# Half of the attention features normalised as features by queries, with the sums spread by transfers

## What was changed

Groups 0 and 1 of each batch entry are no longer turned. A transfer takes the four rows of sums out of the copied result and lays them over 128 partitions, 32 each; VectorE inverts them there; a second transfer stores them in DRAM; four more read them back, each broadcast to the 16 feature rows of one head; VectorE multiplies the whole 128x1024 result by them, and four transfers pack the 4 x 16 rows into `attn_t0`, which is the first operand half of the output projection. Groups 2 and 3 keep the old way. The result buffer becomes two, used by turns; `attn` is half as wide, so that only eight pieces are turned back. The broadcast sums use the memory of `turned`, a buffer of the rotary embedding. The calls on the queue of SyncE stand ahead of and behind the rows of maxima of groups 2 and 3.

```diff
@@ -112,6 +112,10 @@
 OT_UNIT, SPLIT_UNIT = 3, 6
 
 
+DIRECT = 2
+RECIP_UNIT, TIMES_UNIT = 3, 8
+
+
 def shares(total, weights):
 
     sums = [sum(weights[:i]) for i in range(len(weights) + 1)]
...
@@ -204,12 +208,22 @@
         w0_diff = bits[:, 14 * F:18 * F].bitcast(F16).rearrange("p (c n) -> p c n", c=NC)
         k2_u8 = bits[:, 12 * F:14 * F].rearrange("p (c n) -> p c n", c=8)
         o_t = sb("o_t", [P, S], F32)
-        attn = sb("attn", [P, T, D], F32)
-        attn_t = region[:, 0:NC * S].rearrange("p (c n) -> p c n", c=NC)
+        attn = sb("attn", [P, T, P], F32)
+        attn_t0 = sb("attn_t0", [P, S], F32)
+        attn_t1 = region[:, 0:S]
+        attn_t = (attn_t0, attn_t1)
+
+
+        o_second = sb("o_second", [P, S], F32)
+        o_bufs = (o_t, o_second)
+        o_scaled = sb("o_scaled", [P, S], F32)
+        recip_rows = turned
+        sums = sb("sums", [P, S // 32], F32)
+        sums_inv = sb("sums_inv", [P, S // 32], F32)
 
 
         attn_flat = attn[:, :, :].rearrange("p t d -> p (t d)")
-        turn_bufs = ((swapped, turned, rest), (attn_flat[:, 0:S], attn_flat[:, S:2 * S], o_t[:, :]))
+        turn_bufs = ((swapped, turned, rest), (attn_flat, attn_t0[:, :], o_t[:, :]))
         x1_hi = sb("x1_hi", [P, NC, S], F16)
         x1_lo = sb("x1_lo", [P, NC, S], F16)
         y = sb("y", [P, 4, D], F32)
...
@@ -376,6 +391,31 @@
                 for r in range(3):
                     sp.dma_start(q_st[KR + r:KR + r + 1, STACK_OF[g], :, :].rearrange("p j (t n) -> p (j t) n", n=P),
                                  m_parts[:, r, :]).then_inc(m_rows, 16)
+
+            def load_sums(b, g):
+
+                sp.wait_ge(o_copied, b * 8 + 2 * g + 2)
+                sp.sem_inc(sp_passed, 1)
+                sp.dma_start(sums[:, :], o_bufs[g % 2][HD:P:32, :].rearrange("p (c n) -> p c n", n=32)).then_inc(sums_in, 16)
+
+            def spread_inverses(b, g):
+
+                sp.wait_ge(recip_done, b * 4 + g + 1)
+                sp.sem_inc(sp_passed, 1)
+                sp.dma_start(sums_hbm[g].rearrange("j (c n) -> (j c) n", n=32), sums_inv[:, :]).then_inc(inv_stored, 16)
+                sp.wait_ge(inv_stored, (b * DIRECT + g + 1) * 16)
+                sp.sem_inc(sp_passed, 1)
+                for j in range(HG):
+                    sp.dma_start(recip_rows[32 * j:32 * j + HD, :], sums_hbm[g, j].partition_broadcast(HD))\
+                        .then_inc(inv_in, 16)
+
+            def pack(b, g):
+
+                sp.wait_ge(normed, b * 4 + g + 1)
+                sp.sem_inc(sp_passed, 1)
+                for j in range(HG):
+                    sp.dma_start(attn_t0[HD * (HG * g + j):HD * (HG * g + j + 1), :],
+                                 o_scaled[32 * j:32 * j + HD, :]).then_inc(packed, 16)
 
             def load_x(b):
 
@@ -416,8 +456,14 @@
                 stack(b, 3)
                 if not last:
                     load_xt(b + 1, f)
+                load_sums(b, 0)
+                spread_inverses(b, 0)
                 max_rows(b, 2)
+                pack(b, 0)
+                load_sums(b, 1)
+                spread_inverses(b, 1)
                 max_rows(b, 3)
+                pack(b, 1)
                 if not last:
                     store_parts(b + 1, 0)
                     store_parts(b + 1, 1)
@@ -634,7 +680,7 @@
                 pe.wait_ge(o_copied, b * 8 + 2 * g + 2)
                 q = 4 if g < G - 1 else 2
                 for t in range(T):
-                    mm = turn(psum[:, q + t // 4, (t % 4) * P:(t % 4 + 1) * P], o_t[:, t * P:(t + 1) * P])
+                    mm = turn(psum[:, q + t // 4, (t % 4) * P:(t % 4 + 1) * P], o_bufs[g % 2][:, t * P:(t + 1) * P])
                 mm.then_inc(ot_mm, 1)
 
             def attention(b, f, steps, last):
@@ -643,7 +689,7 @@
                 for g in range(G):
                     for u in range(NU):
                         n = (MX_AT if f is not None else MX_AT_FIRST)[NU * g + u]
-                        ot = u == OT_UNIT and g > 0
+                        ot = u == OT_UNIT and g > DIRECT
                         if g == G - 1 and u == 0 and not last:
 
                             project_qk(b + 1, 0, 0)
@@ -653,9 +699,7 @@
                             scores_t(b, f, g, u, 0)
 
 
-                        after_ot = u == OT_UNIT + 1 and 0 < g < G - 1
-                        places = 2 if after_ot else 4
-                        share = [0] * (4 - places) + [spread(n, i, places) for i in range(places)]
+                        share = [spread(n, i, 4) for i in range(4)]
                         take(steps, share[0])
                         if not early:
                             scores_t(b, f, g, u, 1)
@@ -673,8 +717,6 @@
                             if g == G - 1 and not last:
                                 pe.wait_ge(cos_done, (b + 1) * 4 + 1)
                             turn_o(b, g - 1)
-                        if after_ot:
-                            pe.wait_ge(normed, b * 4 + g)
                         take(steps, share[2])
                         take(product, 1)
                         take(steps, share[3])
@@ -703,10 +745,8 @@
 
                     if h == 1 and not last:
                         pe.wait_ge(v_copied, (b + 1) * 2 + 2)
-                    for c in range(NC):
-                        for t in range(4):
-                            mm = turn(psum[:, 2 - 2 * h + c, t * P:(t + 1) * P],
-                                      attn[:, 4 * h + t, c * P:(c + 1) * P])
+                    for t in range(4):
+                        mm = turn(psum[:, 2 - 2 * h, t * P:(t + 1) * P], attn[:, 4 * h + t, :])
                     mm.then_inc(at_mm, 1)
                 if not last:
                     pe.wait_ge(cos_done, (b + 1) * 4 + 2)
@@ -714,12 +754,13 @@
                     pe.wait_ge(wo_in, 16)
                 pe.wait_ge(mx_read, b * MXB + MXB)
                 pe.wait_ge(o_copied, b * 8 + 8)
+                pe.wait_ge(packed, (b + 1) * DIRECT * HG * 16)
                 for t in range(T):
                     if t % 4 == 0:
                         pe.wait_ge(at_copied, b * 2 + t // 4 + 1)
                     for c in range(NC):
                         mm = pe.matmul(psum[:, 4 + t // 2, (t % 2) * D:(t % 2 + 1) * D],
-                                       attn_t[:, c, t * P:(t + 1) * P], w_o[:, c, :],
+                                       attn_t[c][:, t * P:(t + 1) * P], w_o[:, c, :],
                                        start=(c == 0), stop=(c == NC - 1), skip_group_check=True)
                     mm.then_inc(wo_mm, 1)
 
@@ -808,9 +849,11 @@
             def copy_o(b, g, h):
 
                 act.wait_ge(pv_done, b * 36 + NU * g + (5 if h == 0 else NU))
-                if g > 0:
-                    act.wait_ge(ot_mm, b * 4 + g)
-                act.activation(o_t[:, h * BANK:(h + 1) * BANK], psum[:, 6 + h, :], ACT.Copy).then_inc(o_copied, 1)
+                if g >= DIRECT:
+                    act.wait_ge(normed, b * 4 + g - DIRECT + 1)
+                elif not first(b):
+                    act.wait_ge(ot_mm, (b - 1) * (G - DIRECT) + g + 1)
+                act.activation(o_bufs[g % 2][:, h * BANK:(h + 1) * BANK], psum[:, 6 + h, :], ACT.Copy).then_inc(o_copied, 1)
 
             def attention(b, last):
                 for g in range(G):
@@ -827,7 +870,7 @@
                     copy_v(b + 1, 1)
                 for h in range(2):
                     act.wait_ge(at_mm, b * 2 + h + 1)
-                    act.activation(attn_t[:, :, h * BANK:(h + 1) * BANK], psum[:, 2 - 2 * h:4 - 2 * h, :], ACT.Copy)\
+                    act.activation(attn_t1[:, h * BANK:(h + 1) * BANK], psum[:, 2 - 2 * h, :], ACT.Copy)\
                         .then_inc(at_copied, 1)
 
             def mlp_weights():
@@ -962,6 +1005,8 @@
                 yield
                 if n or not first(b):
                     dve.wait_ge(parts_done if n == 0 else rest_done, b * 4 + n)
+                if n == 0 and not first(b):
+                    dve.wait_ge(normed, b * 4 - 2)
                 dve.tensor_tensor(turned, ps, cos_sb[:, :], ALU.mult).then_inc(cos_done, 1)
                 yield
                 dve.wait_ge(cos_done, b * 4 + n + 1)
@@ -1152,17 +1197,33 @@
 
                 q = 4 if g < G - 1 else 2
                 o = psum[:, q:q + 2, :].rearrange("p b (t j d) -> p (b t) j d", t=4, j=HG)
-                dve.wait_ge(ot_mm, b * 4 + g + 1)
+                dve.wait_ge(ot_mm, b * (G - DIRECT) + g - DIRECT + 1)
                 if g or not first(b):
                     dve.wait_ge(normed, b * 4 + g)
                 dve.reciprocal(recip[:, :, :], o[:, :, :, HD]).then_inc(recip_done, 1)
                 dve.wait_ge(recip_done, b * 4 + g + 1)
-                if g == 0 and not first(b):
+                if g == DIRECT and not first(b):
                     dve.wait_ge(at_mm, b * 2)
-                dst = attn[:, :, HG * HD * g:HG * HD * (g + 1)].rearrange("p t (j d) -> p t j d", j=HG)
```

(29 more changed lines are left out.)

## What the kernel has to compute

```python
q, k = rope(heads(x @ wq)), rope(heads(x @ wk))      # 16 heads x 16 features
v = heads(x @ wv)
scores = where(causal, q @ k.T / sqrt(16), -inf)
o = softmax(scores, axis=-1) @ v                     # per head
x = layernorm(x + concat(o) @ wo)
h = relu(s0 * concat(x, -x) @ pm(k0)) * 2            # pm: True -> 1, False -> -1
h = relu(s1 * h @ pm(k1)) * 2
x = layernorm(x + s2 * h @ pm(k2))
```

## Where the time went without the edit

| | before |
|---|---|
| median of 3 runs | 1885.2 us (1879.8 to 1887.2) |
| profiled execution, its own time | 1887.88 us |
| its span | 1886.2 us |
| TensorE busy | 1797.6 us (95%) |
| VectorE busy | 1402.3 us (74%) |
| ScalarE busy | 837.4 us (44%) |
| GpSimd busy | 358.4 us (19%) |
| granted TensorE clock, mean | 0.981 |

### Profiler output for the unedited kernel

How to read it: one execution, slowest core, us unless ns; L and a number is a source line. 1 busy time by engine, 2 the same in 40 slices (tenths; PEclk the granted TensorE clock), 3 DMA queues, 4 the chain that set the end, 5 groups by cost and what they waited for, 6 DMA issues and landing times.

```text
span 1886.2 us, 45836 instructions
## 1 busy us (share of the span) xinstructions
PE 1797.6 (95%) x19137; PEld 953.8 (51%) x19137; DVE 1402.3 (74%) x4347; ACT 837.4 (44%) x984; POOL 358.4 (19%) x358
## 2 busy tenths in 40 slices
PE   6799999999999999999999999999999999999898
PEld 3344655445554545545455455454555445554454
DVE  6876698857988489865897759986698856988234
ACT  1556322763247522564315742277322763237521
POOL 5213020222112220112201212022120231112100
PEclk8699999999999999999999999999999999999999
DMA  8421440224302433205232063121540214401000
GB/s 234 99 60 34 126 101 13 70 51 118 92 24 59 102 90 79 62 11 139 56 76 70 3 157 76 38 70 24 136 101 13 70 40 119 101 13 48 2 1 23
DMA packets 63150, 132.06 MB, mean 70 GB/s; under 512 B 10912, under 2 KB 30112, under 8 KB 56992
## 3 DMA queue, kind: packets, MB, share of 16 engines
q1 hardware_dynamic: 62944, 129.13, 27.2%
HBM read 69.60 MB, written 57.15 MB: 67 GB/s over the span
## 4 chain that ended last, share of the span: by engine, by line
PE 71%; DVE 11%; issue 6%; ACT 5%; DMA 3%; POOL 2%; SPq 1%; POOLq 0%; DVEq 0%; ACTq 0%
PE psum L550 21%; PE psum L520 18%; PE psum L622 9%; PE psum L509 6%; PE psum L536 6%; ACT region L805 4%; PE psum L474 4%; DVE mx L1117 3%; PE psum L451 3%; PE psum L440 3%; DMA k_st<-scratch 2%; PE psum L721 2%; DVE mx L1113 2%; DVE dump L1121 1%; POOL rstd L900 1%
## 5 line engine op out<-in xcount | busy, mean ns | idle before, releaser
L805 ACT ACTIVATE region<-psum 128x1024 f32<-128x1024 f32 x576 | 557.2, 1026 | 268.8 <-PE psum L550 268.3
L1117 DVE TENSOR_REDUCE mx<-psum 128x1 f32<-128x512 f32 (+2 forms) x1120 | 574.4, 525 | 97.1 <-PE psum L550 90.0
L520 PE MATMUL psum<-region,w 128*128 128x512 f16 x2048 | 519.8, 378 | 0.0
L550 PE MATMUL psum<-k_st,q_st 96*32 96x512 bf16 (+7 forms) x3768 | 456.3, 333 | 34.8 <-DVE mx L1113 7.9
L798 ACT ACTIVATE region<-psum 128x512 f16<-128x512 f32 x256 | 152.9, 597 | 556.8 <-PE psum L520 444.7
L550 PE MATMUL psum<-q_st,k_st 99*32 99x512 bf16 (+4 forms) x5976 | 326.8, 328 | 22.6 <-ACT region L805 11.0
L622 PE MATMUL psum<-region,v_all 128*32 128x256 f32 (+3 forms) x4096 | 321.6, 409 | 4.3 <-issue 2.2
L909 POOL TENSOR_SCALAR_AFFINE_SELECT region<-region 128x512 f32<-128x512 f32 x256 | 170.2, 684 | 742.9 <-ACT region L805 741.9
L520 PEld LDWEIGHTS psum<-region,w 128*128 128x128 f16 x2048 | 195.1, 97 | 213.4
L550 PEld LDWEIGHTS psum<-k_st,q_st 96*32 96x32 bf16 (+1 forms) x3768 | 151.9, 96 | 268.3 <-DVE mx L1121 57.1
L1121 DVE CUSTOM_DVE_ANT_0 dump<-psum,tri_sb 128x128 bf16<-128x128 f32 x896 | 235.6, 281 | 0.0
(11 more groups left out here) (94 smaller groups left out, 1254.3 us busy)
## 6 DMA issues: line engine op xcount, KB each, us to landing
scratch<-parts SPq DMA_DIRECT2D x62, 384.0 KB, 4.4
q_st<-scratch SPq DMA_DIRECT2D x31, 768.0 KB, 7.2
k_st<-scratch SPq DMA_DIRECT2D x31, 768.0 KB, 8.4
scratch<-parts SPq DMA_DIRECT2D x62, 256.0 KB, 4.5
region<-in_xt SPq DMA_DIRECT2D x8, 1024.0 KB, 11.6
x_res<-in_x SPq DMA_DIRECT2D x8, 1024.0 KB, 9.7
out<-y SPq DMA_DIRECT2D x16, 512.0 KB, 2.9
scratch<-parts SPq DMA_DIRECT2D x62, 128.0 KB, 4.3
```

The costliest lines, as they stand in the source:

```text
L520: mm = pe.matmul(psum[:, q, :], w1[:, c, o * P:(o + 1) * P], a[:, c, :], start=(c == 0 and i == 0), stop=(c == 7 and i == 1), skip_group_c ...
L550: mm = pe.matmul(psum[i:i + columns[0], bank, col:col + n], weights[..., at + i:at + i + columns[0]], moving, start=start, stop=stop, skip ...
L805: act.activation(probs[:, U % RING, 2 * h:2 * h + 2, :], psum[:, 2 * h:2 * h + 2, :], ACT.Exp, scale=SCALE).then_inc(exp_done, 1)
L1117: op = dve.tensor_reduce(mx[:, g % 2, j, t, a // BANK:a // BANK + 1], psum[:, bank, col:col + wide], AX.X, ALU.max)
```

## Expected

TensorE was taken to set the pace in the attention stage, with VectorE nearly full later. The terms, 17.6 + 5 + 8 - 7 = 23.6 us off 1885.2, gave about 1862 us, range 1848 to 1878.

## On the chip

Faster: a run takes 1.3% less time than it did.

| | before | after |
|---|---|---|
| median of 4 runs | 1882.58 us (1879.80 to 1887.20) | 1858.45 us (1856.52 to 1865.09) |
| ratio after / before | | 0.9873, 95% interval 0.9847 to 0.9899 |
| profiled execution, its span | 1886.2 us | 1854.8 us |
| TensorE busy | 1797.6 us | 1768.1 us |
| VectorE busy | 1402.3 us | 1406.4 us |

The kernel is 24.1 us faster, against 23.6 us forecast (1862 us).

A forecast was written before the change was run, and what follows sets the result against it.

The forecast's parts named there:

- The turns are on the path, 17.6 us: Attention stage: half of 256 turns of the result (35.3 us) removed from TensorE, all of their time on the path.
- Their waits, 8 us: Around the removed turns: weight loads waiting for maxima, maxima waiting for normalisation; 8 us counted for 16 of 32 turns.
- VectorE's wait for the turns mostly goes: On VectorE: the 3.1 us it sat waiting for the turns (78.0 over 25 waits) mostly goes.
- The multiply of group 0 gives back 7 us: Unit 8 of group 1, VectorE full: the added 128x1024 multiply can return up to 10 us; 7 us counted.
- The output projection, 5 us of 9.1: Half of 128 turns of `attn` removed, 9.1 us; the second half of those turns waits for v's copy, so 5 us.
- The transfers fit in: Sums, store and broadcast, about 2 to 4 us each, fit into five units, some 18 us, between reciprocal and multiply.
- The strongest way to the other side: Sums land late behind x's 1 MB load, maxima queue behind broadcasts; each batch loses 4 us: about 1895 us; slower 0.07.

## Looking back

### Why the sum held, and which terms were off

Measured: 24.1 us off 1882.6 us (ratio 0.9873, 0.9847 to 0.9899), forecast 23.6 us. The main cause is shown: groups 0 and 1 of each batch entry are no longer turned by TensorE, and what was arranged around these turns is gone too. The times below are taken between ScalarE's copies of finished groups, which repeat to 0.01 us from entry to entry where the turn of group 1 and the multiply of group 0 fall. The stretch around each group-1 turn went from 18.95 to 16.98 us, the one around each group-0 turn by 0.8 us in the mean (from 14.20 to 14.71 us to 13.20 to 14.20 us). Against it stands one price, 0.81 us per batch entry for one VectorE multiply.

- **The turns are on the path, 17.6 us.** Right in kind, too large in size. With only one piece of each turn left in the old kernel and everything around it kept, the kernel took 1870.4 us, ratio 0.9924, 14.3 us less (11.5 to 17.2). By the repeated stretches, each group-0 turn then gives 0.7 to 0.8 us and each group-1 turn 0.64 us, 11 us in all. Not all of the busy time of the removed matmuls came back as time.
- **Their waits, 8 us.** Right in kind, too small. With no turn, but the two waits and the places of the maxima put back, the kernel took 1869.9 us (ratio 0.9905), and the stretch of group 1 rose from 16.98 to 18.30 us: 1.32 us for each entry, some 10 us in eight, and nothing for group 0 but 0.9 us in the first entry. I had counted these as waits alone. The trace of that run shows VectorE idle for 2.42 us instead of 0.86 ahead of the first maximum of the unit behind the turn, since that unit's maxima are packed into its second half; the change's spreading them over four places is likely the larger part, but waits and places were not run apart. The step that failed is the split of this gain: I took the busy time of the turns at full price and overlooked the regrouping. The two errors have opposite signs, but cancel only in part: 6.6 us too much for the turns, 2 to 3 us too little for what stood around them.
- **VectorE's wait for the turns mostly goes.** Right for the turns removed: 78.0 us in 25 waits became 45.3 us in nine, all for turns of groups 2 and 3.
- **The multiply of group 0 gives back 7 us.** Right. It cost 0.81 us in each of seven entries and 0.56 us in the first, 6.2 us. With it cut to 16 columns the stretch that holds it went from 5.86 to 5.05 us and the kernel took 1854.4 us. Moved whole to a unit without maxima it cost nothing, and the kernel took 1853.1 us (ratio 0.9819).
- **The output projection, 5 us of 9.1.** Right in kind; measured some 3.8 us: with the full turning of `attn` put back, each entry was 0.42 us longer and the end of the run 0.9 us, of which the last is the less certain. The forecast held that the turns ahead of the second copy of v are hidden by the wait for that copy; this wait of TensorE went from 1.7 to 4.8 us in the whole run.
- **The transfers fit in.** Right. With all of them left out, and the reciprocal and both multiplies as good as gone, the kernel took 1854.6 us (ratio 0.9840), as with the multiply of group 0 cut to 16 columns (0.9846). The 16 KB store lands in 1.4 us, a 64 KB broadcast in 2.4 us. In the Trainium skill, the page "DMA: Bandwidth & Descriptors" puts the fixed part of a transfer on the path of gpsimd at about 2.0 us (section "Anatomy of one DMA — SWDGE (gpsimd) path"). The transfers here are issued by SyncE: the store as a whole lands sooner than that, the broadcast a little later, and the measured times decide.
- **The strongest way to the other side**, late sums and maxima queued behind the broadcasts, did not happen: VectorE waited 6.1 us in the whole run for the sums.

The terms by these stretches: 8 x 0.8 (mean) for the turns of group 0 with what stood around them, 7 x 1.97 + 1.57 for those of group 1, 3.8 for the projection, less 6.2 for the multiply, give 19.4 us. So by the terms the forecast was 4 us too high, and that the medians came within 0.5 us of it is in part luck. The measured 24.1 us has an interval of 19 to 29 us. What is over is not in any part of the change that I could isolate; the clock, below, may account for 2 to 3 us of it.

### What to carry to other kernels

Where two engines feed each other in turns, price an added instruction by where it stands and not by its length: 1.2 us of VectorE cost 0.81 us in a unit where it was full and nothing in one where TensorE gave it no work. When a detour is removed, look also for what had been arranged around it: here, around one of the two turns, the waits and the places of the neighbouring matmuls were worth 1.32 us and seven eighths of the turn's own matmuls 0.64 us. And a profiled pair can mislead by the clock; stretches between marks that repeat in every iteration show effects of 0.1 to 0.3% that whole times hide.

### What the runs showed of the hardware

The granted clock is part of the spread between runs of one kernel: of four runs after, those with a mean granted clock of 0.983 to 0.985 took 1856.5 to 1859.2 us and the one with 0.979 took 1865.1 us. In the trace before, TensorE stands still for 3.00 us in entry 3, ahead of the first maxima of the group whose k is being loaded (it landed 10.3 us after its issue), and then (two stretches, columns as above):

```profile
798.00:802.00 4.00, 1.00 (x39) 0.49 (x28) 1.44 (x8) 1.38 (x2) 0.00 (x0) 1.00 0.97 289
802.00:806.00 4.00, 4.00 (x61) 2.98 (x65) 2.45 (x10) 2.01 (x3) 1.23 (x2) 0.65 0.13 49
```

TensorE was busy for 1.00 of 4 us, and the granted clock then fell to 0.65, a mean of the levels 1.2 and 2.4 GHz, while TensorE worked on without a pause. In the Trainium skill, the page "TensorE: Matmul & The Clock Gate" (section "Part 1: The HAM clock gate") says that the gate sets the clock by how busy the array has been of late; the two rows above agree. The whole stretch from the second copy of group 0 to the first of group 1 took 23.25 us there and 20.32 us in entry 6, where TensorE's longest pause was 1.43 us and the clock stayed up. In the traces this happened in entries 0, 3 and 4 before, in none of these stretches after, and in entry 0, 4, 5 or 7 of some kernels of the experiments. In these three entries the stretch was 11.8 us longer before than after (27.47, 23.25 and 22.23 against 22.67, 18.81 and 19.68 us), of which some 2.4 us are the change's; so most of what the profiled pair differs by beyond the terms, 31.4 against 19.4 us, lies there.

Whether the change itself makes such falls rarer stays open. The 14 executions of the kernel before that were timed beside the experiments had a mean granted clock of 0.976 to 0.983, median 0.981; the 24 of the six kernels without the turns of groups 0 and 1 (the kernel after and five of the experiments) had 0.978 to 0.985, median 0.983. At 8.6 us for 0.006, as between the fastest and the slowest of the kernel after, 0.002 make some 3 us, an estimate. No run of this study isolates the reason.

A second thing: ten more transfers for each of groups 0 and 1 cost nothing where it can be read. With the multiply of group 0 cut to 16 columns and the transfers kept (they were at work for 0.24 of the time in the stretch between the two copies of group 1 in entry 1, against 0.02 without them), that stretch and the next took 5.05 and 16.98 us, the same to 0.01 us as with the transfers left out.
